# A routed FFN's bias and scale on a second engine, and weights of a quantised FFN read during the experts

## The chip, the cores and the metric

The kernel runs on one core of one Trainium2 chip, as one program. The metric is the device time of a run in microseconds (us). All data are in the device's memory (HBM) when it starts, and the output is there when it ends. Five engines work side by side and are ordered by semaphores alone: PE (TensorE, matmuls and transposes, its weight loads shown as PEld), DVE (VectorE), ACT (ScalarE), POOL (GpSimd) and SP (SyncE, which only issues DMAs here).

## The reference

A batch of 16 x 256 rows of 256 features passes through four residual stages:

```python
x = x + layer_chosen_linear(layernorm(x))   # ctx[layer_idx]: one of 16 matrices per position
x = x + experts(layernorm(x))               # 8 experts, the best one per row
x = x + attention(layernorm(x), ctx, ctx)   # 16 heads, masked
x = x + quantised_ffn(layernorm(x))         # gate, up, down in emulated NVFP4

# experts, for a row with chosen expert e and its gate probability `score`
h = gelu(x @ W1[e] + b1[e])
o = (h @ W2[e] + b2[e]) * score

# quantised_ffn: weights and activations alike
amax = max(abs(block of 16));  sc = to_fp8(min(amax / 6 * global_scale, 448));  dq = sc / global_scale
q = fp4_round(clip(block / dq, -6, 6)) * dq        # global_scale = 448 * 6 / max(abs(w)) for a weight
y = (silu(q(x) @ q(gate_w).T) * (q(x) @ q(up_w).T))  -> q -> @ q(down_w).T
```

All experts' weights have 256 x 512 and 512 x 256 entries; the three weights of the last FFN have 1024 x 256 entries each, 3 MB together.

## The kernel before, in words

The program is written engine by engine; within an engine the order of the code is the order of execution, and `wait_ge` on a semaphore is the only tie between engines. `Steps.link` (line 54 and around) lets an engine wait for its own last instruction, which it needs before it reads what it has just written. There are four stages.

**Rows to experts** (until about 143 us). The first linear layer is computed on gathered rows, the routing chosen, and each row written by an indirect DMA of POOL (`scatter`, L505) into an HBM table that is sorted by expert.

**Experts** (about 143 to 355 us). The table is read back in 10 groups of 4 tiles of 128 rows (`load_group`, L427, three groups in flight, `row[0..2]`). For tile u of group g PE does `up(u)` (L1098, x W1), after which DVE adds b1 (`hidden`, L1721), ACT applies Gelu (L690), PE transposes (L1106), ACT copies out (L694), PE does `down(u)` (L1115, hidden x W2), and DVE ends the tile in `outs(u)`: add b2 (L1727), multiply by the gate and add the row (L1730), statistics for the next layer norm (L1732, L1734). POOL writes the tile to the HBM array `x_after_ffn` (`rows_back`, L524). Within a group PE's order is up 0, 1, 2, turn 0, 1, up 3, down 0, 1, turn 2, 3, the transposes of the next group's rows (`rows_in`, L1083), down 2, 3. DVE's order is hidden 0, 1, 2, a maximum over part of the context (`context_size`, L1712), the next group's layer norm (`next_rows`, L1686 to L1689), hidden 3, outs 0, the next group's gates (`next_scores`, L1695 to L1705, which end in the factors `sco`), outs 1, 2, 3. PE's `up(2)` waits until `hidden(0)` has emptied its bank. The expert number of a tile is read into a register by `value_load` (a TENSOR_LOAD in the listings), since b1, b2, W1 and W2 are addressed with it.

**The pause, and attention** (about 355 to 620 us). When the last tile is in HBM, SP reads all rows back into `X2` (L442, nine DMAs, the first two of two tiles each) and behind them the three weights (`wraw`, L447). DVE settles from the maxima that the short form of attention may be used (`flag`), and a batch of 256 rows and 64 keys is then a step. For each batch b and half q: PE computes scores (L1210); DVE adds the mask (`masked`, L1886), subtracts the maximum (`shift`, L1891, L1894); ACT takes Exp (`exps`, L772); PE transposes (`probs_in`, L1219), ACT copies (L777), PE weighs the values (L1235), DVE divides (`divide`, L1899, L1900), PE projects (L1250), DVE adds the bias (`add_rows`, L1908), POOL adds the result to X2 (`add_rows`, L581), and DVE takes the statistics (`new_stats`, L1913), for which it waits on POOL's add. PE's `probs_in` of one half also waits for `masked` of the next. DVE works in the quantisation of the weights between these: `weight_sizes` (L1808, L1811: maxima of blocks, four parts) in batches 1 to 4, `weight_maxima` behind batch 4, scales in batch 5, inverses in 6, then eight slots of `weight_rounded` in batches 7 to 14, each behind a `weight_scaled` of POOL (L555) and a `weight_half` of ACT (L731). The maxima of the whole weights go through one PARTITION_ALL_REDUCE of POOL (L565).

**Quantised FFN** (about 620 us to the end). Before it every engine but SP counts up `s_cdone` after a `drain`, and DVE waits for all four; DVE then makes the factors of the layer norm from ACT's square root (L892, L2040 to L2042). This stage is not touched by the change.

## Time and profile before

| | |
|---|---|
| runs | 877.5, 879.84 and 882.53 us; median 879.84 us |
| the profiled execution | 877.5 us, of which the profile's span is 875.7 us |
| busy in the span | PE 651.4 us (74%), PEld 470.7 (54%), DVE 642.1 (73%), ACT 414.2 (47%), POOL 163.5 (19%) |
| mean granted TensorE clock | 0.867 of full speed |
| HBM | 39.38 MB read, 15.93 MB written |

The profile is of one execution. A timeline row gives start, duration, engine, line, operation and tiles; what stands in brackets is how long the engine had been idle before, and whose work it then waited for. "issue" is idle time in which the engine waited for nothing that the profile shows. The line numbers are those of the kernel before.

### The profile page before, as it was taken

The page shows a single profiled execution, that of the slowest core. Times are in us where ns is not written, and L with a number is a line of the kernel's source. Part 1 is how long each engine was busy: PE and PEld are TensorE (multiplying, and loading weights), DVE is VectorE, ACT ScalarE, POOL GpSimd, SP SyncE. Part 2 cuts the span into 40 slices and gives each one's busy share as a digit, 9 for nine tenths or more (in the row PEclk, how much of TensorE's full clock was granted, in tenths as well). Part 3 has the DMA queues.
Part 4 walks back from the last instruction along what each step waited for, and adds up shares of the span by engine and source line. Part 5 has one row for each costly group of instructions (what it writes and reads, how often), then busy time and mean ns, then how long its engine had stood idle before and what let it go on. Part 6 is the DMA issues. An engine that isn't in the chain of part 4 may idle for free.

```text
span 875.7 us, 14118 instructions
## 1 busy us (share of the span) xinstructions
PE 651.4 (74%) x3935; PEld 470.7 (54%) x3944; DVE 642.1 (73%) x1585; ACT 414.2 (47%) x696; POOL 163.5 (19%) x208
## 2 busy tenths in 40 slices
PE   5599871988898898468898999998245655675574
PEld 3487650555655565357777888876112332343343
DVE  5388886565666674357979888886459999899995
ACT  1343311232322232255444575655466777877773
POOL 6447652121111122201101212210000000000000
PEclk9699995999999999778988999999776778977887
DMA  8876544111211100630000000000000000000001
GB/s 324 281 245 209 208 138 122 44 51 46 57 54 54 44 24 23 196 144 1 1 0 0 1 0 0 0 1 1 3 1 1 7 18 24 24 12 12 24 24 49
DMA packets 30955, 53.97 MB, mean 62 GB/s; under 512 B 4973, under 2 KB 23806, under 8 KB 29760
## 3 DMA queue, kind: packets, MB, share of 16 engines
q1 hardware_dynamic: 24768, 39.29, 13.6%
q0 software_dynamic: 5568, 13.61, 4.5%
q10 hardware_dynamic: 576, 0.55, 0.2%
q8 instruction: 20, 0.33, 0.2%
q14 instruction: 23, 0.19, 0.1%
HBM read 39.38 MB, written 15.93 MB: 63 GB/s over the span
## 4 chain that ended last, share of the span: by engine, by line
PE 21%; DVE 20%; ACT 8%; issue 6%; DMA 1%; POOLq 1%; SPq 1%; DVEq 1%; ACTq 0%; POOL 0%
PE bank L1235 4%; PE bank L1193 4%; PE quad L1219 3%; DVE hh L2114 2%; PE bank L1250 2%; DVE ctxs L2065 2%; ACT x L899 2%; PE bank L1432 2%; DVE nS L1886 2%; DVE nM L1891 2%; DVE ctxs L2053 1%; PE quad L1210 1%; DVE nS L1894 1%; DVE x L2087 1%; ACT hqT L945 1%
## 5 line engine op out<-in xcount | busy, mean ns | idle before, releaser
L1098 PE MATMUL quad<-W1s,xts 128*128 x160 | 83.5, 660 | 20.4 <-DVE hid L1721 20.4
L1432 PE MATMUL bank<-dT,hqT 128*128 128x256 bf16 x256 | 53.3, 379 | 44.7 <-ACT hqT L945 44.7
L1115 PE MATMUL bank<-W2s,hidT 128*128 x320 | 74.1, 382 | 0.3 <-ACT hidT L694 0.3
L524 POOL DMA_INDIRECT x_after_ffn<-row,niU x40 | 39.6, 989 | 177.2 <-DVE row L1734 171.1
L690 ACT ACTIVATE hid<-hid 128x512 f32<-128x512 f32 x40 | 25.3, 632 | 97.9 <-DVE hid L1721 97.8
L1115 PEld LDWEIGHTS bank<-W2s,hidT 128*128 128x128 f32 x320 | 59.3, 190 | 15.0 <-issue 8.2
L1235 PE MATMUL bank<-nVB,nPT 128*128 128x34 f32 x512 | 63.0, 279 | 0.0
L1432 PEld LDWEIGHTS bank<-dT,hqT 128*128 128x128 bf16 x256 | 32.1, 133 | 57.0 <-ACT hqT L945 47.2
L1235 PEld LDWEIGHTS bank<-nVB,nPT 128*128 128x128 f32 x512 | 59.6, 191 | 3.7
L581 POOL TENSOR_TENSOR X<-fo,X 128x256 f32 (+1 forms) x32 | 21.8, 681 | 210.5 <-DVE fo L1908 202.1
L1098 PEld LDWEIGHTS quad<-W1s,xts 128*128 128x128 f32 x160 | 31.0, 205 | 56.0 <-issue 55.7
L777 ACT COPY nPT<-quad 128x1024 f32<-128x1024 f32 x32 | 32.5, 1015 | 57.1 <-PE quad L1219 57.1
L1721 DVE TENSOR_TENSOR hid<-quad,b1s 128x512 f32<-128x512 f32 x40 | 27.6, 689 | 40.7 <-PE quad L1098 29.4
L1219 PE MATMUL quad<-ident,nS 128*128 128x128 f32 x256 | 39.7, 305 | 18.5 <-DVE nS L1886 16.3
L2114 DVE SCALAR_TENSOR_TENSOR hh<-quad,gmx,sil 128x512 f32<-128x512 f32 x64 | 45.1, 744 | 11.0 <-ACT sil L921 7.9
L1886 DVE TENSOR_TENSOR nS<-quad,maskS 128x1024 f32<-128x1024 f32 x32 | 39.0, 1218 | 14.2 <-PE quad L1210 14.2
L1047 PE MATMUL quad<-ctxs,hid 128*128 x160 | 41.9, 416 | 4.8 <-ACT hid L640 2.0
L1219 PEld LDWEIGHTS quad<-ident,nS 128*128 128x128 f32 x256 | 33.2, 162 | 20.1 <-DVE nS L1886 15.1
L505 POOL DMA_INDIRECT rows_by_expert<-row,pi x38 | 38.2, 1004 | 28.2 <-DVE pi L1619 18.2
L498 POOL DMA_INDIRECT xg<-in_x,idxu x38 | 37.2, 979 | 27.6 <-DVE lgt L1575 11.9
L1894 DVE TENSOR_TENSOR nS<-nS,nM 128x512 f32<-128x512 f32 x64 | 41.4, 687 | 1.1
L1409 PE MATMUL quad<-uT,xqT 128*128 128x512 bf16 x128 | 37.0, 397 | 6.6 <-DVE hh L2114 5.4
(322 smaller groups left out, 1511.3 us busy)
## 6 DMA issues: line engine op xcount, KB each, us to landing
row<-rows_by_expert SPq DMA_DIRECT2D x40, 134.0 KB, 2.1
W1s<-in_ctxO SPq DMA_DIRECT2D x4, 1024.0 KB, 7.9
ctxs<-in_ctxT SPq DMA_DIRECT2D x4, 1024.0 KB
W1s<-in_W SPq DMA_DIRECT2D x8, 512.0 KB, 3.8
W2s<-in_W SPq DMA_DIRECT2D x8, 512.0 KB, 5.1
out<-yo SPq DMA_DIRECT2D x16, 256.0 KB, 2.1
X<-x_after_ffn SPq DMA_DIRECT2D x7, 516.0 KB, 8.3
b1s<-in_b SPq DMA_DIRECT2D x1, 2048.0 KB, 8.3
```

The source lines that it names most:

```text
L498: pool.indirect_dma_start(xg[g % NXG][:, u, :], None, x, bass.IndirectOffsetOnAxis(ap=idxu[:, 4 * g + u:4 * g + u + 1], axis=0)).then_inc( ...
L505: pool.indirect_dma_start(rows_d, bass.IndirectOffsetOnAxis(ap=pi[:, g % 3, u:u + 1], axis=0), row[g % 3][:, u, :], None, bounds_check=E2 ...
L524: pool.indirect_dma_start(x2_d, bass.IndirectOffsetOnAxis(ap=niU[:, h, u:u + 1], axis=0), row[h][:, u, 0:XW], None, bounds_check=NT - 1, o ...
L1047: ins = pe.matmul(quad[:, u, 0:CW], xz[g % 2][:, u, z, c, :], ctxs[:, bass.ds(ex, 1), c, :].rearrange("p o s -> p (o s)"), start=z + c == ...
L1098: ins = pe.matmul(bank[2 + u % 2][:], xt[:, u, c, :], W1s[:, bass.ds(ex, 1), c, :].rearrange("p o s -> p (o s)"), start=c == 0, stop=c == ...
L1115: ins = pe.matmul(bank[6 + u % 2][:, 0:D], hidT[:, u % 2, c, :], W2s[:, bass.ds(ex, 1), c, :].rearrange("p o s -> p (o s)"), start=c == 0, ...
L1219: ins = pe.transpose(turned[:, k, c * P:(c + 1) * P], nS[q][:, 4 * k + 2 * c:4 * k + 2 * c + 2, :].rearrange("p h s -> p (h s)"), ident[:])
L1235: ins = pe.matmul(bank[7][:, n * 2 * VW:(n + 1) * 2 * VW], nPT[q][:, k, c * P:(c + 1) * P], nVB[h][:, n, :], start=True, stop=True)
L1432: ins = pe.matmul(bank[(1, 7)[u // 2]][:, (u % 2) * D:(u % 2 + 1) * D], hqT[:, u % 2, c, :], dT[:, c, :], start=c == 0, stop=c == FT - 1)
L1886: tt(nS[q][:].rearrange("p (k m) s -> p k m s", k=4), scored.rearrange("p k (m s) -> p k m s", m=4), maskS[:, q, S - KW:S].unsqueeze(1).un ...
L1894: tt(half, half, bc(nM[q][:, HG * k:HG * k + HG], KW), ALU.subtract).then_inc(n_sub, 1)
L2114: v.scalar_tensor_tensor(hh[u // 2][:, o:o + 512], bank[4 + k][:], gmx[:, 11:12], sil[:, u % 2, k * 512:(k + 1) * 512], ALU.mult, ALU.mult ...
```

## The change

- In the experts DVE's `outs(u)` has one instruction less and no `value_load`: POOL computes `row + sco * b2[expert]` for a whole group beforehand (`rows_biased`: four multiplications of 128x256, one addition of 128x1024), and DVE multiplies PE's result by `sco` and adds that row. `outs(0)` waits for it (`s_rb`). POOL does this for the next group between its first and its second write of the present one, after `next_scores` (`s_rsc`).
- `context_size` is done in two halves of eight batches each, one ahead of the first `next_rows` and one ahead of the loop over groups.
- The three weights are read by SP behind the first three `load_group`, into a place in SBUF that is free in the experts.
- SP reads the rows of X2 from tile 4 on only when the first two tiles have landed.
- The four `weight_sizes` and `weight_maxima` stand in the pause; scales, rounding, inverses and activation scales follow in batches 2 to 5, the eight slots in batches 6 to 13, all at the place `between` (behind `keys_in`, ahead of the first `add_rows`) where before most stood `behind` (ahead of the second `add_rows`). `late` is gone: `new_stats` stands at its place in every batch.
- ACT takes the second part of the rows through the layer norm before it waits for the third part, and in batch 0 does `exps` before `queries_out`.
- POOL's `drain` at the end of the attention stage is gone, and the wait counts three.

The core of the diff (the lists of batches of ACT and POOL, the cut of the scales into parts, the semaphores and most places in SBUF are left out):

```diff
-        boundc = sb("boundc", [P, NG2 - 1])
+        boundc = sb("boundc", [P, 2])
...
-        oT = sb("oT", [P, 2, D], F32, ea)
+        oT = xts[:, 1].rearrange("p u c t -> p u (c t)")
...
+        wraw = sb("wraw", [P, 3, FT * D], F32, ec)
...
+            for n, w in enumerate((gate_w, up_w, down_w)):
+                sp.dma_start(wraw[:, n, :], w.rearrange("p t d -> p (t d)")).then_inc(s_wr, 16)
...
+                if t == 4:
+                    sp.wait_ge(s_cx[0], 16)
...
-            for n, w in enumerate((gate_w, up_w, down_w)):
-                sp.dma_start(wraw[:, n, :], w.rearrange("p t d -> p (t d)")).then_inc(s_wl, 16)
...
+            def rows_biased(g, h):
+
+                pool.wait_ge(s_xb, g * 4 + 4)
+                pool.wait_ge(s_rsc, g + 1)
                 for u in range(4):
+                    ex = pool.value_load(b_exp[0:1, bass.ds(g * 4 + u, 1)], min_val=0, max_val=E2 - 1)
+                    if u == 0:
+                        pool.sem_inc(s_idle, 1)
+                    ins = pool.tensor_tensor(oT[:, u, :], b2s[:, bass.ds(ex, 1), :].rearrange("p o s -> p (o s)"),
+                                             sco[:, 1 + h, u:u + 1].broadcast_to([P, D]), ALU.mult)
+                ins.then_inc(s_rbt, 1)
+                pool.wait_ge(s_rbt, g + 1)
+                pool.sem_inc(s_idle, 1)
+                pool.tensor_tensor(row[h][:, :, 0:D], oT, row[h][:, :, 0:D], ALU.add).then_inc(s_rb, 1)
+
+            def rows_back(g, h, us=range(4)):
+                for u in us:
                     pool.wait_ge(s_x2, g * 4 + (u + 1))
                     pool.sem_inc(s_idle, 1)
                     pool.indirect_dma_start(x2_d, bass.IndirectOffsetOnAxis(ap=niU[:, h, u:u + 1], axis=0),
                                             row[h][:, u, 0:XW], None, bounds_check=NT - 1,
                                             oob_is_err=False).then_inc(s_sc2[h], 16)
 
+            rows_biased(0, 0)
             with pool.Fori(0, NTR) as i:
                 for h in range(3):
-                    rows_back(i * 3 + h, h)
+                    rows_back(i * 3 + h, h, range(1))
+                    rows_biased(i * 3 + (h + 1), (h + 1) % 3)
+                    rows_back(i * 3 + h, h, range(1, 4))
             rows_back(NG2 - 1, 0)
...
-                with pool.Fori(0, 2) as i:
-                    batch(i * 2 + 1, p=i + 2)
-                    batch(i * 2 + 2)
                 weight_maxima()
-                batch(5, p=4)
-                batch(6)
+                batch(1, p=2)
+                batch(2)
+                batch(3, p=3)
...
-            pool.drain().then_inc(s_cdone, 1)
...
+                    if first:
+                        exps(b, 0)
                     if not last and not end:
                         queries_out(b + 1, 1 - h)
                         if b is not NB - 2:
                             rows_norm(b + 2)
-                    if not end:
+                    if not end and not first:
...
-                rows_roots(2)
-                act.activation(tscr[:], tscr[:], ACT.Exp)
                 act.wait_ge(s_nm2, 2)
                 rows_norm(1)
                 rows_out(1)
+                rows_roots(2)
+                act.activation(tscr[:], tscr[:], ACT.Exp)
                 act.wait_ge(s_nm2, 3)
                 batch(0, 0, first=True, p=1)
...
-                st.link(v.reciprocal(sco[:, 1 + h, :], sco[:, 0, :]))
+                v.reciprocal(sco[:, 1 + h, :], sco[:, 0, :]).then_inc(s_rsc, 1)
                 v.sem_inc(s_idle, 1)
 
             def experts(g, h, i, last=False):
-
-                def context_size():
-
-                    red(boundc[:, bass.ds(g, 1)], ctxs[:, bass.ds(i * 5 + (0, 2, 4)[h], 2), :, 0:S].rearrange("p b c s -> p (b c) s"),
-                        AX.XY, ALU.max, apply_absolute_value=True)
 
                 def expert(u):
                     return v.value_load(b_exp[0:1, bass.ds(g * 4 + u, 1)], min_val=0, max_val=E2 - 1)
...
                        ALU.add).then_inc(s_hb, 1)
 
                 def outs(u):
-                    ex = expert(u)
                     v.wait_ge(s_o, g * 4 + (u + 1))
-                    tt(oT[:, u % 2, :], bank[6 + u % 2][:, 0:D], b2s[:, bass.ds(ex, 1), :].rearrange("p o s -> p (o s)"),
-                       ALU.add).then_inc(s_ot, 1)
+                    if u == 0:
+                        v.wait_ge(s_rb, g + 1)
+                    v.scalar_tensor_tensor(row[h][:, u, 0:D], bank[6 + u % 2][:, 0:D], sco[:, 1 + h, u:u + 1], row[h][:, u, 0:D],
+                                           ALU.mult, ALU.add).then_inc(s_ot, 1)
                     v.wait_ge(s_ot, g * 4 + (u + 1))
-                    st.link(v.scalar_tensor_tensor(row[h][:, u, 0:D], oT[:, u % 2, :], sco[:, 1 + h, u:u + 1], row[h][:, u, 0:D],
-                                                   ALU.mult, ALU.add))
                     st.link(v.bn_stats(bst[:, 0, u, :], row[h][:, u, 0:D]))
                     v.sem_inc(s_idle, 1)
                     v.bn_aggr(row[h][:, u, D:XW], bst[:, 0, u, :]).then_inc(s_x2, 1)
...
                 hidden(1)
                 hidden(2)
                 if not last:
-                    context_size()
                     next_rows(g + 1, (h + 1) % 3, i + (h + 1) // 3)
                 hidden(3)
                 outs(0)
...
                 outs(2)
                 outs(3)
 
+            def context_size(n):
+                red(boundc[:, n:n + 1], ctxs[:, n * NB // 2:(n + 1) * NB // 2, :, 0:S].rearrange("p b c s -> p (b c) s"), AX.XY, ALU.max,
+                    apply_absolute_value=True)
+
+            context_size(0)
             next_rows(0, 0, 0)
             next_scores(0, 0)
+            context_size(1)
             with v.Fori(0, NTR) as i:
-                st.enter(i, 3 * (8 + 2 * 4))
+                st.enter(i, 3 * (7 + 4))
                 for h in range(3):
...
+                v.wait_ge(s_wr, 16 * 3)
+                weight_sizes(0, stn)
                 inverse_rows(0, stn)
+                weight_sizes(1, stn)
                 keys_in(0, 0, 0)
+                inverse_rows(1, stn)
+                weight_sizes(2, stn)
                 v.wait_ge(n_bo, 1)
                 tt(boS[:], boS[:], bank[7][:, 0:D], ALU.add).then_inc(n_fo, 1)
-                inverse_rows(1, stn)
                 masked(0, 0)
                 shift(0, 0)
                 inverse_rows(2, stn)
                 keys_in(0, 1, 1)
                 masked(0, 1)
                 shift(0, 1)
+                weight_sizes(3, stn)
+                stn.need()
+                weight_maxima()
                 masked(1, 0)
                 v.wait_ge(n_fo, 1)
-                v.wait_ge(s_wl, 16 * 5)
-
-                def batch(b, h, p, first=False, between=None, behind=None, late=()):
+
+                def batch(b, h, p, first=False, between=None):
                     divide(b - 1, 0)
                     shift(b, 0)
                     keys_in(p, b + 1, 1 - h)
...
                     add_rows(b - 1, 0, first)
                     masked(b, 1)
                     divide(b - 1, 1)
-                    for q in late or ():
-                        new_stats(b - 2, q)
-                    if late is not None:
-                        new_stats(b - 1, 0)
+                    new_stats(b - 1, 0)
                     shift(b, 1)
-                    if behind:
-                        behind()
                     add_rows(b - 1, 1, first)
                     masked(b + 1, 0)
-                    if late is not None:
-                        new_stats(b - 1, 1)
-
-                batch(1, 1, 1, first=True, behind=lambda: weight_sizes(0, stn))
-                batch(2, 0, 1, behind=lambda: weight_sizes(1, stn))
-                batch(3, 1, 2, behind=lambda: weight_sizes(2, stn))
-                batch(4, 0, 2, behind=lambda: weight_sizes(3, stn))
-                stn.need()
-                weight_maxima()
-                batch(5, 1, 3, behind=lambda: weight_scales(stn), late=None)
-                batch(6, 0, 3, late=(0, 1), between=lambda: weight_inverses(stn), behind=lambda: activation_scales(stn))
+                    new_stats(b - 1, 1)
+
+                batch(1, 1, 1, first=True)
+                batch(2, 0, 1, between=lambda: weight_scales(stn))
+                batch(3, 1, 2, between=lambda: weight_rounding(stn))
+                batch(4, 0, 2, between=lambda: weight_inverses(stn))
+                batch(5, 1, 3, between=lambda: activation_scales(stn))
                 with v.Fori(0, SLOTS // 2) as i:
                     stn.enter(i, 2 * (2 + 2 + 2))
-                    batch(i * 2 + 7, 1, i + 4, behind=lambda: weight_rounded(i * 2, stn))
-                    batch(i * 2 + 8, 0, i + 4, behind=lambda: weight_rounded(i * 2 + 1, stn))
+                    batch(i * 2 + 6, 0, i + 3, between=lambda: weight_rounded(i * 2, stn))
+                    batch(i * 2 + 7, 1, i + 4, between=lambda: weight_rounded(i * 2 + 1, stn))
                     stn.leave(SLOTS // 2)
+                batch(NB - 2, 0, NB // 2 - 1)
...
-            v.wait_ge(s_cdone, 4)
+            v.wait_ge(s_cdone, 3)
...
```

DVE in a group of the experts, before: the end of `next_scores`, then all of `outs(1)` (`oT` is a temporary, `s_o` counts PE's results).

```order
L54 REGISTER_ALU
L1705 RECIPROCAL sco<-sco 128x4 [waits s_v]
L54 REGISTER_ALU
L1716 TENSOR_LOAD b_exp [waits s_v]
L1716 ISA x2
L1727 ISA [waits s_o]
L1727 TENSOR_TENSOR oT<-bank,b2s 128x256
L1730 SCALAR_TENSOR_TENSOR row<-oT,sco,row 128x256 [waits s_ot]
L54 REGISTER_ALU
L1732 BN_STATS bst<-row 128x6 [waits s_v]
L54 REGISTER_ALU
L1734 BN_AGGR row<-bst 128x2 [waits s_v]
```

And now, the same place; the next `outs` follows directly.

```order
L1730 RECIPROCAL sco<-sco 128x4 [waits s_v]
L1748 SCALAR_TENSOR_TENSOR row<-bank,sco,row 128x256 [waits s_o]
L1751 BN_STATS bst<-row 128x6 [waits s_ot]
L54 REGISTER_ALU
L1753 BN_AGGR row<-bst 128x2 [waits s_v]
L1748 SCALAR_TENSOR_TENSOR row<-bank,sco,row 128x256 [waits s_o]
L1751 BN_STATS bst<-row 128x6 [waits s_ot]
L54 REGISTER_ALU
L1753 BN_AGGR row<-bst 128x2 [waits s_v]
```

The TENSOR_LOAD, the addition of b2 and the wait between the two are gone.

POOL in the loop over groups, before: the writes of tiles 0 to 3 of one group.

```order
L522 ISA
L524 DMA x_after_ffn<-row,niU 4096x258 [waits s_x2]
L522 REGISTER_ALU
L524 DMA x_after_ffn<-row,niU 4096x258 [waits s_x2]
L522 REGISTER_ALU
L524 DMA x_after_ffn<-row,niU 4096x258 [waits s_x2]
L522 REGISTER_ALU
L524 DMA x_after_ffn<-row,niU 4096x258 [waits s_x2]
```

And now, behind the write of tile 0 and three of the four multiplications (`xts` is where `oT` lies): the fourth, the addition, and the writes of tiles 1 and 2.

```order
L531 ISA
L531 TENSOR_LOAD b_exp
L531 ISA x2
L534 ISA
L534 TENSOR_TENSOR xts<-b2s,sco 128x256
L539 TENSOR_TENSOR row<-xts,row 128x4x256 [waits s_rbt]
L543 REGISTER_ALU
L545 DMA x_after_ffn<-row,niU 4096x258 [waits s_x2]
L543 REGISTER_ALU
L545 DMA x_after_ffn<-row,niU 4096x258 [waits s_x2]
```

Four loads, four multiplications and an addition stand between the write of tile 0 and that of tile 1.

DVE in the pause, before: from the first instruction behind the branch to the second part's statistics (`rs` and `nm` are the factors of the layer norm) and the third's first.

```order
L1916 TENSOR_REDUCE own<-ownh 128x2 [waits s_kbz]
L1791 RECIPROCAL rs<-sd 128x2 [waits s_csd,s_vn]
L1792 SCALAR_TENSOR_TENSOR nm<-X,rs 128x2 [waits s_vn]
L1880 TENSOR_TENSOR nKB<-nK,own 128x256 [waits s_cke]
L1920 TENSOR_TENSOR boS<-boS,bank 128x256 [waits s_wo]
L1791 RECIPROCAL rs<-sd 128x2 [waits s_csd]
L1792 SCALAR_TENSOR_TENSOR nm<-X,rs 128x2 [waits s_vn]
L1886 TENSOR_TENSOR nS<-quad,maskS 128x1024 [waits n_S]
L1891 TENSOR_REDUCE nM<-nS 128x16 [waits n_add]
L1894 TENSOR_TENSOR nS<-nS,nM 128x512 [waits s_vn]
L1894 TENSOR_TENSOR nS<-nS,nM 128x512
L1791 RECIPROCAL rs<-sd 128x28 [waits s_csd]
```

And now, from the same instruction on.

```order
L1947 TENSOR_REDUCE own<-ownh 128x2 [waits s_kbz]
L1832 TENSOR_REDUCE wblk<-wraw 128x64 [waits s_wr,s_vn]
L1835 TENSOR_REDUCE wblk<-wraw 128x2x16
L1815 RECIPROCAL rs<-sd 128x2 [waits s_csd]
L1816 SCALAR_TENSOR_TENSOR nm<-X,rs 128x2 [waits s_vn]
L1832 TENSOR_REDUCE wblk<-wraw 128x64
L1835 TENSOR_REDUCE wblk<-wraw 128x2x16
L1911 TENSOR_TENSOR nKB<-nK,own 128x256 [waits s_cke]
L1815 RECIPROCAL rs<-sd 128x2 [waits s_csd]
L1816 SCALAR_TENSOR_TENSOR nm<-X,rs 128x2 [waits s_vn]
L1832 TENSOR_REDUCE wblk<-wraw 128x64
L1835 TENSOR_REDUCE wblk<-wraw 128x2x16
```

Three of the four `weight_sizes` now stand ahead of the first `masked`, the first of them ahead of the factors of the first rows.

POOL from the pause on, now: the copy of the context, the all-reduce, and the first addition of attention rows.

```order
L599 COPY nCB<-ctxs 128x256 [waits n_kv]
L589 ISA
L589 ISA gmx<-gmx 128x3 [waits s_wmx]
L605 ISA [waits n_fo]
L605 TENSOR_TENSOR X<-fo,X 128x256
L599 COPY nCB<-ctxs 128x256 [waits n_kv]
L605 TENSOR_TENSOR X<-fo,X 128x256 [waits n_fo] x4
```

Before, four copies and eight additions lay ahead of the all-reduce (L565 there); now it stands right behind the second copy, and the first addition of all stands behind it.

## Rows read from the trace of the kernel before

**Rows 1.** Waits of PE, 165 to 352 us: us in total, times, longest

```profile
PE quad L1098 <- DVE hid L1721: 20.4, 9, 2.4
```

**Rows 2.** Timeline: start, us, what ran [idle before <-releaser]; the first group

```profile
152.95 6.29 PE L1098 MATMUL quad<-W1s,xts 128*128 x12
```

**Rows 3.** Timeline of PE and DVE, one group of the experts

```profile
210.50 0.42 DVE L1727 TENSOR_TENSOR oT<-bank,b2s 128x256 f32<-128x256 f32 x1 [0.57 <-issue]
210.68 3.68 PE L1098 MATMUL quad<-W1s,xts 128*128 x8
210.96 0.48 DVE L1730 SCALAR_TENSOR_TENSOR row<-oT,sco,row 128x256 f32<-128x256 f32 x1
212.82 0.42 DVE L1727 TENSOR_TENSOR oT<-bank,b2s 128x256 f32<-128x256 f32 x1 [0.59 <-issue]
215.78 0.69 DVE L1721 TENSOR_TENSOR hid<-quad,b1s 128x512 f32<-128x512 f32 x1 [1.22 <-issue]
216.71 1.98 PE L1098 MATMUL quad<-W1s,xts 128*128 x4 [2.35 <-DVE hid L1721]
219.45 1.21 DVE L1712 TENSOR_REDUCE boundc<-ctxs  x1
...
229.97 3.60 PE L1098 MATMUL quad<-W1s,xts 128*128 x8
```

**Rows 4.** Timeline, start of the last group and end of the experts

```profile
332.15 3.60 PE L1098 MATMUL quad<-W1s,xts 128*128 x8
...
355.33 0.27 PE L1143 MATMUL bank<-ident,bound 128*8 128x128 f32 x1 [2.82 <-DVE bound L1759]
```

**Rows 5.** Busy PE, PEld, DVE, ACT, POOL, then PEclk, DMA: two groups

```profile
184.60:205.40 20.80, 18.46 (x74) 12.06 (x73) 12.94 (x36) 5.78 (x11) 4.18 (x4) 0.92 0.17 48
205.40:224.70 19.30, 16.95 (x75) 11.42 (x74) 12.94 (x36) 5.77 (x11) 3.93 (x4) 1.00 0.18 51
```

**Rows 6.** Groups by form of POOL: busy us, mean ns | idle before

```profile
L524 POOL DMA_INDIRECT x_after_ffn<-row,niU x40 | 39.6, 989 | 177.2 <-DVE row L1734 171.1 <-issue 4.7 <-DMA x_after_ffn<-row,niU 1.3
L581 POOL TENSOR_TENSOR X<-fo,X 128x256 f32 x20 | 13.7, 683 | 143.5 <-DVE fo L1908 143.5
```

**Rows 7.** Timeline of the pause, ACT and DVE

```profile
373.62 0.35 ACT L722 ACTIVATE sd<-X,epsc 128x28 f32<-128x28 f32 x1 [3.23 <-DMA X<-x_after_ffn]
...
383.32 1.22 DVE L1886 TENSOR_TENSOR nS<-quad,maskS 128x1024 f32<-128x1024 f32 x1 [8.01 <-PE quad L1210]
389.10 1.23 DVE L1886 TENSOR_TENSOR nS<-quad,maskS 128x1024 f32<-128x1024 f32 x1 [1.98 <-PE quad L1210]
```

**Rows 8.** Waits of PE in 389 to 602 us

```profile
PE quad L1219 <- DVE nS L1886: 16.3, 11, 2.5
```

**Rows 9.** Timeline of DVE in the attention stage

```profile
394.91 0.42 DVE L1908 TENSOR_TENSOR fo<-bank,boS 128x256 f32<-128x256 f32 x1 [0.34 <-PE bank L1250]
398.11 0.42 DVE L1913 BATCH_NORM_STATS2 st<-X 128x6 f32<-128x256 f32 x1
400.89 1.98 DVE L1808 TENSOR_REDUCE wblk<-wraw 128x64 f32<-128x1024 f32 x1
402.80 1.00 DVE L1811 TENSOR_REDUCE wblk<-wraw 128x32 f32<-128x512 f32 x1
...
553.81 1.21 DVE L1886 TENSOR_TENSOR nS<-quad,maskS 128x1024 f32<-128x1024 f32 x1
567.02 1.21 DVE L1886 TENSOR_TENSOR nS<-quad,maskS 128x1024 f32<-128x1024 f32 x1
```

**Rows 10.** Timeline of POOL around its one all-reduce

```profile
458.79 0.38 POOL L565 PARTITION_ALL_REDUCE gmx<-gmx  x1 [5.58 <-issue]
467.61 0.63 POOL L581 TENSOR_TENSOR X<-fo,X 128x256 f32<-128x256 f32 x1 [8.43 <-issue]
```

**Rows 11.** Timeline, from the attention stage to the quantised one

```profile
622.44 0.33 ACT L892 ACTIVATE sd<-mv,epsc 128x37 f32<-128x37 f32 x1 [1.31 <-DVE mv L1782]
626.25 0.39 DVE L2040 RECIPROCAL rs<-sd 128x37 f32<-128x37 f32 x1 [3.85 <-POOLq L619]
```

82 lines of the change are left out of this document (46 added, 36 removed).

## The prediction

> **What bounds the kernel now.** I read the page first: its 40 slices show no engine full throughout, so the stages have to be read one by one. I then took the waits of PE stage by stage, the timeline of one period of each stage, and last the rows around the two joins between stages.
>
> In the experts PE waits for one thing: nine times, 20.4 us in total, `up(2)` waits for the bank that DVE's `hidden(0)` has to empty [rows 1]. In a quiet group `up(0)` starts at 210.68, the wait is 2.35 us, and the next group starts at 229.97: 19.29 us, of which 16.94 without the wait [rows 3]. DVE comes late to `hidden(0)` (215.78) because `outs(1)` to `outs(3)` follow each other every 2.32 us (210.50, 212.82), while PE does a tile in about 1.9 (the two `up` at 210.68 take 3.68). So DVE sets the period through one wait, and PE is the bound right behind it. In group 0, where no `outs` lies ahead, all three `up` run in one piece [rows 2]. The granted clock is 1.00 (2.4 GHz) in the group from 205.4 and 0.92 in the one from 184.6, which is 1.5 us longer (20.80 against 19.30); PE had stood still for over 2 us before it fell to 1.2 GHz for a stretch [rows 5]. From 152.95 to the start of the last group at 332.15 nine groups take 179.2 us, 19.9 each [rows 2, 4].
>
> In the pause DVE is idle for 8.01 us before `masked(0,1)` and 1.98 before `masked(1,0)` [rows 7]. What it waits for is PE's queries of batch 1, whose rows stand on ACT behind the root of the third part, which lands last (ACT idles 3.23 us for it).
>
> In attention a steady batch takes 13.21 us (553.81 to 567.02), with PE full; the twelve batches from 389.10 to 567.02 take 177.9 us, 14.8 each [rows 7, 9]. PE's own waits there are 16.3 us in 11 pieces, nearly all for `masked` [rows 8], and the longest fall behind the block sizes, which hold DVE 1.98 + 1.00 us at a time [rows 9].
>
> At the end of attention DVE idles 3.85 us for POOL's `drain` alone [rows 11].
>
> **Experts.** Per `outs` DVE loses the addition with its gap (210.50 to 210.96, 0.46 us) and the idle 0.57 us of the register load [rows 3]: 2.32 - 1.03 = 1.29 us, below PE's 1.9. `outs(3)` can then end some 1.4 us after PE's last `down`, and `hidden(0)`, with the 1.22 us of issue it has today, can start 2.6 us after `up(0)` does and end at 3.3; `up(1)` ends at 3.68. So the wait goes, with 0.3 us to spare, and what is late next is PE itself: 16.94 us a group. The context maximum of 1.21 us a group also leaves DVE; it lay beside PE work. Its two halves cost four times that (4.8 us) each: the first fits the load of the first rows, the second delays `hidden(0)` of group 0, at most 1.2 us, taken as 0.7.
> The waits give 20.4 - 0.7 = 19.7. Nine groups at 16.94 would be 152.5 instead of 179.2; group 0 had no wait to lose and has its own slow start (12 matmuls in 6.29 us against 3.68 + 1.98), some 1.3 us with the context maximum, so the first nine give 25.4 and the last its wait and a part at the lower clock, 2.8: together 28.2. That is the value if a PE without pauses keeps the higher clock. I take 27.5, leaving 0.7 for what is left of the wait in some groups. Ends: 15 and 29.
> POOL's part: four writes of 0.99 us (today they stand far apart), four multiplications and an addition of four times the size. From the attention additions, 0.68 us for 128x256 [rows 6], that is 5.5 us, and with 0.6 to 1.4 us for each register load 7.9 to 11; with the writes 12 to 15 us of a 16.94 us period. It starts when `next_scores` is done (about 13 us into the group) and `outs(0)` of the next wants it at 27: 14 us for 8 to 11. So `s_rb` should be there. The writes of tiles 1 to 3 come up to 8 us later; their rows are read again two groups later. A page bears on the 0.68: the Trainium skill, Perfetto Trace Analysis, GPSIMD Engine Instruction, holds such spans unreliable and wants them timed by the spacing of starts; the additions above stand alone, so no row can correct it, and only the margin, not the sum, rests on it.
> **Last outs.** PE ended at 355.33 - 2.82 = 352.51, and DVE's tail until then was 2.6 us [rows 4]; it becomes 1.4. Gain 1.2 (0 to 2).
>
> **Pause.** DVE gets three passes of 2.9 us ahead of `masked(0,1)`, and one with the maxima (3.5 us) behind it. DVE was free from 383.32 - 8.01 = 375.31; half of the three passes lies in earlier idle time while PE and ACT start up, so it is free at 375.3 + 8.7 - 4.3 = 379.7. ACT's path gets the 3.23 us of waiting and the table load behind it out of the way, 4.9 us, so PE is ready at about 379 too. `masked(0,1)` comes 3.6 us earlier, `masked(1,0)` after another 1.22 + 2.5 + 3.5 at about 387.0 to 387.5 instead of 389.10. Gain 1.6; ends: 5 (all passes hidden) and a loss of 2 (the first pass delays the first rows by its full length). First rows alone and the earlier weights change nothing here: DVE starts after POOL's memsets, and the weights have 200 us to land.
>
> **Attention.** Twelve batches at 13.2 are 158.5. To that come: the four parts of the scales in batches 2 to 5, each up to one block-size pass; `between` stands where DVE has about 1 us to spare, so I take 1.0 each, 4.1 in all (0 to 8); the eight slots, moved to the same place, 0.3 a batch for seven, 2.1 (0 to 4); stretches at the lower clock 2.5 (0 to 6). That would be 167.2.
> **A new wait.** POOL's all-reduce needs other code: 5.58 us of issue ahead of it, and 8.43 us between its end and the next addition, of which some is the wait for that addition's input [rows 10]; I take 7.5 for the code. Today this falls where no `new_stats` waits. In the new order the first load lies in the pause, but the second stands between the all-reduce and POOL's first addition, and by the listing it carries that addition's wait, so it starts only when `fo` is there (395.33 today). 7.5 us and 0.7 for the addition end 8.2 us behind `fo`; DVE is at that `new_stats` 2.8 us behind it (394.91 + 0.42 to 398.11) [rows 9]. DVE stands 5.4 us, behind it `shift(1,1)`, which ACT and PE wait for; less some slack, 5.0 us (0 if the code loads ahead of the wait, 7 at most). 172.2 instead of 177.9: gain 5.7; batches 13 and 14 about even. I take 5.5; ends: a loss of 3, a gain of 14.
>
> **Drain.** Of the 3.85 us ACT's root must still be had: 0.33 and the handover, about 0.8 after DVE's idle began (622.40) [rows 11]. Gain 3.0 (2 to 3.5).
>
> **Sum**, against the profiled execution (877.5 us, span 875.7): 27.5 + 1.2 + 1.6 + 5.5 + 3.0 = 38.8, so 838.7. That execution is the fastest of the three; the median stands 2.3 us above it, and I add half of that: **840 us**.
>
> **Rivals.**
> A: the waits go but the lower clock stays (15 in 100). For it: nine groups of 19.29 less the first one's wait would be 171.3 us and not 179.2, so some five have such a stretch of 1.5 us, and attention has them too, where PE never stands as long as 2.5 us [rows 8]. Against it: they begin right at or just behind the wait. The experts give 19.7 instead of 27.5: 848 us.
> B: no stall at the all-reduce, and `between` is free (10 in 100). For it: the 8.43 us may have begun before the input came. Gain in attention 14: 832 us.
> C: DVE is held by POOL (8 in 100). POOL's addition reads two tensors of SBUF for some 2.7 us in each group, and DVE's instructions from SBUF meet it: if one of them waits for all of it, near `hidden(0)`, most of the wait comes back. At 2 us a group the experts lose 20 of their 27.5: 860 us. For it: both engines have never worked on SBUF beside each other in this stage. Against it: in that part DVE reads PSUM, and in attention POOL's additions take 0.68 us beside a busy DVE [rows 6]. The Trainium skill, SBUF - State Buffer, Who interferes with whom, says that the pair of ports is an exclusive lock and that a VectorE instruction with two SBUF inputs, or one in a 2-port mode, blocks against such a GpSimd one for its whole length. By that the layer norm's four instructions of `next_rows` could be held and `outs` and `hidden` not; no row of this stage shows it yet.
> D: POOL sets the pace and the kernel gets slower (5 in 100). Place: `outs(0)` waits for `s_rb`, and behind it on DVE lie all `outs`, and PE's `down(2)`. The experts' gain is 19.9 minus POOL's period, ten times; with the other gains of 11.3 the kernel is slower from a period of 21 us on. That needs register loads and multiplications at 3 us each instead of 1.3 to 2.1. At 22 us: 878.8 + 21 - 11 = 889 us.
> E: PE finds another wait of the same size in the experts, as DVE's order is otherwise kept, and the all-reduce takes the rest (3 in 100): 878 us.
> The forecast itself has 59 in 100, with its own range of 832 to 849.
>
> **Numbers.** Half a per cent, 4.4 us, is about what a measurement of this kernel can tell from no change. Faster by more: forecast, A, B, C, 0.92. Within: E, 0.03. Slower: D, 0.05. The range that leaves D, E and some of C and B out is 827 to 861.
>
> **What would show it.** In the changed profile: PE's waits for `hid` near zero and groups of 17.0 us with the clock at 1.00; DVE's `outs` every 1.9 us, with PE as releaser; no DVE wait for POOL at `outs(0)`, and POOL's chain done some 3 to 6 us ahead; `masked(1,0)` about 34 us behind the end of PE's last `down` instead of 36.6 [rows 4, 7]; a DVE wait of 4 to 6 us for POOL at the first `new_stats`; steady batches of 13.2 to 13.7; the square-root step at the end of attention without POOL. Wrong it would be if groups stay above 18 us (A's clock or C or D by the releaser), or if scales at `between` make PE wait over 2 us a batch.

## The result: 821.9 us, below the predicted range

The changed kernel takes 821.86 us (median of 11 runs, 816.4 to 824.8) against 880.74 us for the kernel before (12 runs beside them). The ratio is 0.933, 95% interval 0.930 to 0.935. The forecast was 840 us with a range of 827 to 861: the direction was right, the gain of 59 us was half as large again as predicted. The profiled execution took 822.81 us.

The page of the changed kernel (busy time and share of each engine, then the granted clock in 40 slices):

```profile
span 821.1 us, 14039 instructions
PE 632.3 (77%) x3935; PEld 463.2 (56%) x3944; DVE 622.4 (76%) x1538; ACT 413.9 (50%) x696; POOL 211.2 (26%) x259
PEclk9599997799999999698999999997657887987797
```

Cut at the same instructions in both traces, the 54.6 us between the spans (875.7 and 821.1) fall into these stretches:

| stretch | before | after | gain | predicted |
|---|---|---|---|---|
| start of the experts | 152.95 | 153.10 | -0.15 | 0 |
| experts, first `up` to last `down` | 199.56 | 167.39 | 32.2 | 27.5 |
| last `down` to masked(1,0) | 36.59 | 32.17 | 4.4 | 1.2 + 1.6 |
| masked(1,0) to masked(15,0) | 205.85 | 188.41 | 17.4 | 5.5 |
| masked(15,0) to the start of the last aggregates | 25.24 | 23.89 | 1.35 | 0 |
| from there to ACT's first x | 7.00 | 5.68 | 1.3 | 3.0 |
| ACT's first x to the end | 248.55 | 250.46 | -1.9 | 0 |

**Experts.** The costliest group of PE, which in [rows 1] stood 20.4 us idle for DVE, and four windows of one group each (columns: length, busy time of each engine, granted clock, DMA):

```profile
L1123 PE MATMUL quad<-W1s,xts 128*128 x160 | 74.6, 606 | 0.2 <-issue 0.2
```

```profile
153.10:171.09 17.99, 17.83 (x74) 12.18 (x74) 13.05 (x29) 6.25 (x12) 7.98 (x10) 0.94 0.62 218
171.09:187.68 16.59, 16.59 (x74) 11.56 (x73) 10.15 (x31) 5.66 (x11) 8.97 (x10) 1.00 0.23 66
204.27:220.97 16.70, 16.66 (x74) 11.56 (x72) 10.16 (x31) 5.66 (x11) 8.74 (x10) 1.00 0.21 59
...
304.14:320.49 16.35, 16.02 (x65) 10.64 (x63) 7.14 (x16) 4.56 (x8) 7.29 (x6) 1.00 0.09 30
```

The waits are gone and PE is busy through the whole group, at the full clock in every group but the first; [rows 5] had 20.80 and 19.30 us. The timeline of one group answers to [rows 3]:

```profile
204.27 5.62 PE L1123 MATMUL quad<-W1s,xts 128*128 x12
204.47 0.48 DVE L1748 SCALAR_TENSOR_TENSOR row<-bank,sco,row 128x256 f32<-128x256 f32 x1 [0.45 <-PE bank L1140]
204.52 2.35 POOL L539 TENSOR_TENSOR row<-xts,row 128x1024 f32<-128x1024 f32 x1 [0.18 <-POOL xts L534]
206.97 0.69 DVE L1741 TENSOR_TENSOR hid<-quad,b1s 128x512 f32<-128x512 f32 x1 [1.23 <-PE quad L1123]
207.03 1.01 POOL L545 DMA_INDIRECT x_after_ffn<-row,niU  x1 [0.16 <-issue]
...
214.33 0.48 DVE L1748 SCALAR_TENSOR_TENSOR row<-bank,sco,row 128x256 f32<-128x256 f32 x1 [1.01 <-PE bank L1140]
218.16 0.61 POOL L534 TENSOR_TENSOR xts<-b2s,sco 128x256 f32<-128x256 f32 x1 [0.62 <-issue]
218.94 2.09 POOL L534 TENSOR_TENSOR xts<-b2s,sco 128x256 f32<-128x256 f32 x3 [0.17 <-issue]
```

DVE now waits for PE at `hidden(0)` and at each `outs`, where PE waited for DVE. All three `up` run in one block of 5.3 to 5.6 us. POOL's addition ends at 206.87, and `outs(0)`, which needs it, starts at 214.33 when PE's bank is there: 7.5 us of margin.

**Pause.** The rows that answer to [rows 4, 7]:

```profile
322.05 0.27 PE L1168 MATMUL bank<-ident,bound 128*8 128x128 f32 x1 [1.56 <-DVE bound L1783]
337.42 0.17 DVE L1815 RECIPROCAL rs<-sd 128x2 f32<-128x2 f32 x1 [3.25 <-ACT sd L744]
337.70 1.98 DVE L1832 TENSOR_REDUCE wblk<-wraw 128x64 f32<-128x1024 f32 x1
340.49 0.35 ACT L744 ACTIVATE sd<-X,epsc 128x28 f32<-128x28 f32 x1 [0.24 <-DMA X<-x_after_ffn]
345.37 1.22 DVE L1917 TENSOR_TENSOR nS<-quad,maskS 128x1024 f32<-128x1024 f32 x1
352.66 1.21 DVE L1917 TENSOR_TENSOR nS<-quad,maskS 128x1024 f32<-128x1024 f32 x1
```

masked(0,1) and masked(1,0) start with no idle time ahead of them. DVE stands 3.25 us for ACT's second root, and from 337.42 on it is the bound of the pause.

**Attention.** POOL's first addition behind the all-reduce, and what waited for it (timeline of the changed kernel):

```profile
352.88 0.39 POOL L589 PARTITION_ALL_REDUCE gmx<-gmx  x1 [20.43 <-DVE gmx L1841]
...
357.99 0.42 DVE L1939 TENSOR_TENSOR fo<-bank,boS 128x256 f32<-128x256 f32 x1 [0.34 <-PE bank L1275]
...
366.47 0.63 POOL L605 TENSOR_TENSOR X<-fo,X 128x256 f32<-128x256 f32 x1 [13.21 <-issue]
367.13 0.43 DVE L1944 BATCH_NORM_STATS2 st<-X 128x6 f32<-128x256 f32 x1 [5.86 <-POOL X L605]
371.53 1.97 PE L1244 MATMUL quad<-ident,nS 128*128 128x128 f32 x8 [5.61 <-DVE nS L1917]
```

The predicted stall is there (5.86 us of DVE, 5.61 of PE). Yet attention gained three times what was forecast. PE's waits for DVE there, against the 16.3 us of [rows 8]:

```profile
PE quad L1244 <- DVE nS L1917: 8.7, 6, 5.6
```

And the batches one by one, each from one masked(b,0) to the next (us; worked out from the starts of DVE's L1886 or L1917):

| batch | 1 | 2 | 3 | 4 | 5 | 6 | 7 | 8 | 9 | 10 | 11 | 12 | 13 | 14 |
|---|---|---|---|---|---|---|---|---|---|---|---|---|---|---|
| before | 14.9 | 17.0 | 14.4 | 16.7 | 15.8 | 17.9 | 13.5 | 13.2 | 13.4 | 14.4 | 13.4 | 13.2 | 13.4 | 14.5 |
| after | 17.6 | 15.5 | 12.4 | 16.4 | 12.8 | 13.2 | 12.0 | 13.4 | 12.0 | 13.4 | 12.0 | 13.4 | 12.1 | 12.0 |
| late_stats (below) | 11.4 | 13.4 | 12.4 | 14.8 | 12.8 | 13.2 | 12.0 | 13.4 | 12.0 | 13.4 | 12.0 | 13.4 | 12.1 | 12.0 |
| slots_behind (below) | 16.5 | 14.3 | 12.4 | 14.8 | 14.1 | 13.5 | 13.2 | 14.5 | 13.2 | 13.6 | 13.2 | 14.2 | 11.9 | 11.8 |

Batch 14 of the changed kernel holds no weight work and takes 12.02 us; batch 13 holds the last slot and takes 12.06. So 12.0 us is what a bare batch of this kind costs. The windows say why the batch that the prediction took for bare was not (changed kernel first, then the kernel before: the very stretch from which the 13.21 us came, the one behind it, and the slot at the end of the first):

```profile
478.10:491.53 13.43, 13.30 (x118) 11.73 (x118) 11.61 (x22) 9.27 (x19) 3.07 (x4) 1.00 0.00 0
491.53:503.56 12.03, 11.87 (x106) 10.17 (x106) 11.36 (x22) 8.03 (x17) 3.41 (x5) 1.00 0.00 0
529.04:541.07 12.03, 11.57 (x104) 9.84 (x104) 10.33 (x19) 6.36 (x14) 1.37 (x2) 1.00 0.01 2
```

```profile
553.81:567.02 13.21, 12.13 (x106) 10.32 (x105) 11.56 (x22) 8.96 (x18) 3.06 (x4) 1.00 0.00 0
567.02:580.43 13.41, 13.30 (x119) 11.47 (x118) 11.67 (x23) 8.27 (x16) 3.06 (x4) 1.00 0.01 1
```

```profile
566.14 0.63 DVE L1871 TENSOR_TENSOR wq<-wb,wblkb 128x512 f16 x2 [0.18 <-DVE wb L1869]
```

With 118 matmul records (context work for the next pair) PE is busy for 13.30 of 13.4 us, so a bare batch of this kind takes 13.4 as well, or 0.1 less; no run has one without weight work. With 106 records PE needs 12.0, and before it stood idle for 1.1 of 13.21.

**Drain.** Against [rows 11]:

```profile
564.96 2.21 DVE L1806 BATCH_NORM_AGGREGATE mv<-st 128x2 f32<-128x6 f32 x32 [0.16 <-DVE st L1944]
569.70 0.39 DVE L2070 RECIPROCAL rs<-sd 128x37 f32<-128x37 f32 x1 [2.53 <-DVEq L2065]
```

POOL is gone from the bracket, but DVE's own queue stands there now.

### The profile page after: what moved, and what is told of

It is laid out like the page before. It is cut to its first block, busy times and chain, and to the rows that moved or that the text cites. A ratio compares the mean times of both kernels' runs of the same rounds, so it can differ in the third digit from the quotient of the medians.

```text
span 821.1 us, 14039 instructions
## 1 busy us (share of the span) xinstructions
PE 632.3 (77%) x3935; PEld 463.2 (56%) x3944; DVE 622.4 (76%) x1538; ACT 413.9 (50%) x696; POOL 211.2 (26%) x259
## 3 DMA queue, kind: packets, MB, share of 16 engines
q1 hardware_dynamic: 24768, 39.29, 14.5%
## 4 chain that ended last, share of the span: by engine, by line
DVE 22%; PE 21%; issue 8%; ACT 7%; DVEq 1%; POOL 0%; ACTq 0%; DMA 0%; POOLq 0%
PE bank L1260 4%; PE quad L1244 3%; DVE hh L2144 3%; PE bank L1275 2%; PE bank L1457 2%; DVE ctxs L2095 2%; DVE nS L1917 2%; DVE nM L1922 2%; ACT x L924 2%; DVE ctxs L2083 2%; DVE nS L1925 2%; PE quad L1235 1%; PE quad L1425 1%; DVE x L2117 1%; PE quad L1434 1%
## 5 line engine op out<-in xcount | busy, mean ns | idle before, releaser
L1123 PE MATMUL quad<-W1s,xts 128*128 x160 | 74.6, 606 | 0.2 <-issue 0.2
L605 POOL TENSOR_TENSOR X<-fo,X 128x256 f32<-128x256 f32 (+1 forms) x32 | 21.8, 683 | 166.9 <-DVE fo L1939 153.7
L712 ACT ACTIVATE hid<-hid 128x512 f32<-128x512 f32 x40 | 25.3, 633 | 75.5 <-DVE hid L1741 75.5
L1123 PEld LDWEIGHTS quad<-W1s,xts 128*128 128x128 f32 x160 | 29.5, 193 | 32.7 <-issue 32.0
L1244 PE MATMUL quad<-ident,nS 128*128 128x128 f32 x256 | 37.2, 292 | 11.3 <-DVE nS L1917 10.1
L946 ACT ACTIVATE sil<-quad,gmx 128x512 f32<-128x512 f32 x64 | 40.6, 684 | 4.1 <-PE quad L1425 2.3
L794 ACT ACTIVATE nS<-nS 128x512 f32<-128x512 f32 x64 | 37.0, 628 | 9.1 <-DVE nS L1925 6.3
```

What stands on the lines that cost most here:

```text
L946: act.activation(sil[:, u % 2, k * 512:(k + 1) * 512], bank[2 + k][:], ACT.Silu, scale=gmx[:, 8:9]).then_inc(s_sil, 1)
L1123: ins = pe.matmul(bank[2 + u % 2][:], xt[:, u, c, :], W1s[:, bass.ds(ex, 1), c, :].rearrange("p o s -> p (o s)"), start=c == 0, stop=c == ...
L1244: ins = pe.transpose(turned[:, k, c * P:(c + 1) * P], nS[q][:, 4 * k + 2 * c:4 * k + 2 * c + 2, :].rearrange("p h s -> p (h s)"), ident[:])
```

## The experiments

Fifteen runs, measured on four occasions, each beside its own runs of the kernel before (medians 879.8 to 881.3 us). Each ratio is to those, and times of two occasions are compared by their ratios.

**1. The experts' part alone.** The kernel before with `rows_biased`, the one-instruction `outs` and the two `context_size` calls, nothing else.

```diff
-                rows_back(i * 3 + h, h)
+                rows_back(i * 3 + h, h, range(1))
+                rows_biased(i * 3 + (h + 1), (h + 1) % 3)
+                rows_back(i * 3 + h, h, range(1, 4))
...
+                    v.scalar_tensor_tensor(row[h][:, u, 0:D], bank[6 + u % 2][:, 0:D], sco[:, 1 + h, u:u + 1], row[h][:, u, 0:D],
+                                           ALU.mult, ALU.add).then_inc(s_ot, 1)
```

> The kernel before with the experts' part of the change alone (POOL's biased rows, `outs` in one instruction, the context maximum outside the loop); pause, attention and drain as before. Theory 1, the parts are independent: the experts take 167.4 us from the first `up` to the last `down` as in the changed kernel (199.6 before), the tail 1.35 us, and attention from masked(1,0) to masked(15,0) stays at 205.9 us; about 844 to 847 us. Theory 2, a part of the 17.4 us that attention gained comes with the experts (the clock that PE is granted later depends on how it worked before): attention is then 4 us or more shorter here too, below 842 us.

846.0 us, ratio 0.961 (0.957 to 0.965), span 843.0. Attention takes 205.97 us (205.85 before), each batch within 0.1 us of its value before. The experts' part gains 32.7 us of span alone, and attention is as long as before. What attention gained has to be found in attention.

**2. The place of the weight work.** Three runs; in the first batches 3 and 4 and the second slot of the loop change alike.

```diff
-batch(2, 0, 1, between=lambda: weight_scales(stn))
+batch(2, 0, 1, behind=lambda: weight_scales(stn))
...
-batch(i * 2 + 6, 0, i + 3, between=lambda: weight_rounded(i * 2, stn))
+batch(i * 2 + 6, 0, i + 3, behind=lambda: weight_rounded(i * 2, stn))
```

> The changed kernel with the scales of batches 2 to 4 and the eight slots of weights put back behind `shift(b,1)`; the activation scales of batch 5 stay where they are, and the block sizes stay in the pause. Theory 1, the place itself is worth something (DVE's work ahead of `add_rows` lies beside PE work, behind `shift(b,1)` it delays masked(b+1,0)): attention from masked(1,0) to masked(15,0) takes 195 to 198 us instead of 188.4, about 829 to 832 us. Theory 2, the place is worth nothing or costs a little, as predicted, and the gain is the block sizes' leaving: attention 186 to 190 us, 820 to 823 us.

The second is made from the kernel before:

```diff
                     if between:
                         between()
+                    if behind:
+                        behind()
                     add_rows(b - 1, 0, first)
...
                     if behind:
-                        behind()
+                        pass
```

> The kernel before with one edit: all weight work of attention (block sizes in batches 1 to 4, scales in 5 and 6, slots in 7 to 14) moved from behind `shift(b,1)` to ahead of `add_rows(b-1,0)`. Theory 1 (the place is worth something): attention from masked(1,0) to masked(15,0) falls from 205.9 to 190 to 198 us, and DVE's nS waits of PE (16.3 us) mostly go; 866 to 872 us. Theory 2 (the place is worth nothing, the gain is the sizes' leaving): 203 to 208 us in attention, 876 to 882 us.

869.3 us (ratio 0.986) and 923.7 us (1.047): both lose over 40 us, which no theory had. One waiting row of each (place_behind, ACT, 430 to 560 us; before_between, DVE, 350 to 640 us) tells why:

```profile
ACT wb L753 <- DVE wq L1902: 31.5, 7, 4.5
```

```profile
DVE wb L1868 <- ACT wb L731: 34.7, 8, 4.3
```

A slot goes POOL, ACT, DVE through one buffer. Moved on DVE alone, it comes 4 to 5 us after ACT wants to go on, or 4 us before ACT has it, once per slot, and ACT or DVE stands in the middle of its attention work. So these two runs do not price the place. In batches 1 to 4, where only DVE works, place_behind takes 16.6, 14.4, 13.7 and 17.1, in all 61.8 against 61.9 us. That does not price the place of the scales either: these four batches hold the stall of experiment 4, and with the same code in them other runs take 58.0 to 64.2 us.

For the slots the third run keeps the handshake one batch deep (slots 1 to 7 follow behind `shift(b,1)` in batches 6 to 12):

```diff
-batch(5, 1, 3, between=lambda: activation_scales(stn))
+batch(5, 1, 3, between=lambda: activation_scales(stn), behind=lambda: weight_rounded(0, stn))
```

> The changed kernel with the eight weight slots of DVE put behind `shift(b,1)`, one batch earlier than now (batches 5 to 12), so that the handshake with ACT and POOL stays one batch deep as in the kernel before; all else as changed. Theory 1, the bare batch takes 12.0 us without and 13.4 with context work, and a slot behind `shift(b,1)` adds 1.2 to 1.4 us to the batches without context work only, as in the kernel before: 5 to 6 us more, 826 to 829 us. Theory 2, the place does not matter and the batches of the kernel before were longer for another reason: 820 to 824 us.

824.4 us, ratio 0.938 (0.934 to 0.942), between the two theories. In the profiled executions batches 5 to 12 sum to 109.6 against 102.4 us: 7.2 more for eight slots. It is 1.2 to 1.3 in batches 5, 7, 9 and 11, 0.3 or less in 6 and 10, and 1.1 and 0.8 in 8 and 12, which ran at a granted clock of 0.88. The 102.4 us are the same within 0.1 in the changed kernel and in every run below that is made from it. The total hides 3.9 us of the 7.2, since batches 1, 2 and 4 were shorter in this execution, and 2.0 more in the last stage. The place is worth 0.9 us a slot.

**3. Block sizes.** The kernel before, with `weight_sizes` of batches 1 to 4 at the other place (one of four lines).

```diff
-batch(2, 0, 1, behind=lambda: weight_sizes(1, stn))
+batch(2, 0, 1, between=lambda: weight_sizes(1, stn))
```

> The kernel before with its four passes of block sizes (batches 1 to 4) ahead of `add_rows(b-1,0)` and not behind `shift(b,1)`; scales and slots stay where they were. In the kernel before batches 1 to 4 take 14.9, 17.0, 14.4 and 16.7 us, against 12.0 and 13.4 bare. Theory 1, no place in a batch hides 3 us of DVE: the four batches keep at least 9 of their 12 us more, 876 to 882 us in all. Theory 2, about 1 us each is hidden there and the lower clock of batches 2 and 4 goes: 4 to 6 us less, 873 to 876 us.

877.7 us, ratio 0.996 (0.995 to 0.998). Batches 1 to 4 of the profiled execution take 16.1, 16.5, 14.7 and 16.4, in all 63.7 (63.1 before) against 50.8 bare. This execution was the slowest of eleven (883.05 us); before_between, which has the passes at the same place, takes 60.5 us for the four. So a pass of 3 us is hidden at neither place, and 10 to 13 us of these batches go only when the passes leave them. In all the kernel is 0.4% faster; whether that is the 2.6 us of before_between stays open.

**4. The stall.**

```diff
+                    if late:
+                        new_stats(b - 2, 0)
+                        new_stats(b - 2, 1)
-                    new_stats(b - 1, 0)
+                    if not first:
+                        new_stats(b - 1, 0)
...
-batch(2, 0, 1, between=lambda: weight_scales(stn))
+batch(2, 0, 1, between=lambda: weight_scales(stn), late=True)
```

> The changed kernel with the two row statistics of batch 0 taken from batch 1 to batch 2, so that DVE does not wait for POOL's first addition behind the all-reduce. Theory 1, the stall is the wait alone: batch 1 falls from 17.6 to about 12.5 us and batch 2 from 15.5 to 13.5 to 14.5; 814 to 817 us. Theory 2, POOL's code loading holds something else just as long (the `fo` buffer, or the scales of batch 2, which wait for the all-reduce): batches 1 and 2 together stay above 31 us, 820 to 823 us.

813.7 us, ratio 0.923 (0.920 to 0.926). Attention falls from 188.4 to 178.4: 10 us, not 6. And the other way round, one small instruction more:

```diff
                 weight_maxima()
+                pool.tensor_tensor(X2[:, 0, 0:1], X2[:, 0, 0:1], X2[:, 0, 0:1], ALU.add)
                 batch(1, p=2)
```

> The changed kernel with one more POOL instruction, an addition of one column that waits for nothing, right behind the all-reduce. In the changed kernel POOL's first addition starts 7.6 us after its input (358.83 to 366.47), and 13.2 us after the all-reduce. Theory 1, POOL starts to load the code for additions only when the first such instruction has its input: the small addition takes the load at once, starts some 7 to 8 us behind the all-reduce (360 to 361.5), the first real addition follows directly, DVE's stall falls from 5.9 to 0 to 1.5 us, and about 4 to 9 us of the 10 that the stall costs come back: 812 to 818 us. Theory 2, the code needs 13 us from the end of the all-reduce: the small addition starts at about 366, nothing changes, 820 to 823 us.

813.5 us, ratio 0.925 (0.921 to 0.929), attention 178.5. POOL's timeline of late_stats and then of pool_touch:

```profile
352.34 0.39 POOL L589 PARTITION_ALL_REDUCE gmx<-gmx  x1 [20.29 <-DVE gmx L1841]
364.89 0.63 POOL L605 TENSOR_TENSOR X<-fo,X 128x256 f32<-128x256 f32 x1 [12.16 <-issue]
```

```profile
353.25 0.39 POOL L589 PARTITION_ALL_REDUCE gmx<-gmx  x1 [20.53 <-DVE gmx L1842]
360.58 0.18 POOL L620 TENSOR_TENSOR X<-X 128x1 f32<-128x1 f32 x1 [6.94 <-issue]
360.74 0.63 POOL L605 TENSOR_TENSOR X<-fo,X 128x256 f32<-128x256 f32 x1
```

The small addition waits for nothing and starts 6.94 us behind the all-reduce; the real one follows at once, 6 us earlier than in the changed kernel. In late_stats the first addition starts 7.07 us behind the end of `fo`, its input, and in the changed kernel 8.05 (358.42 to 366.47; the 358.83 in the expectation is a misreading). So the 7 to 8 us begin when the first addition's input is there, not when the all-reduce ends. The Trainium skill (GPSIMD Engine Reference, Instruction dispatch) says that the first call of a freshly loaded POOL kernel pays a code load of about 6 us, with no instruction in the profile to show it; these traces have 6.9 to 8.1 us of it.

Why 10 us and not 5.9: the clock. Batches 1, 2 and 4 of the changed kernel, then batches 1 and 2 of pool_touch:

```profile
352.66:370.26 17.60, 13.23 (x117) 11.39 (x116) 10.07 (x17) 7.79 (x17) 1.36 (x3) 0.90 0.01 1
370.26:385.76 15.50, 14.23 (x102) 12.26 (x102) 11.68 (x25) 8.41 (x18) 1.45 (x3) 0.78 0.00 1
...
398.16:414.60 16.44, 14.98 (x118) 13.41 (x118) 12.97 (x21) 8.54 (x18) 1.48 (x3) 0.90 0.00 0
```

```profile
353.03:364.60 11.57, 11.54 (x104) 9.82 (x103) 9.91 (x17) 7.62 (x17) 1.52 (x4) 1.00 0.01 2
364.60:377.80 13.20, 13.14 (x117) 11.57 (x116) 11.68 (x24) 8.44 (x18) 1.40 (x3) 1.00 0.00 1
```

Behind its 5.6 us of standing PE works at 1.2 GHz for a part of batches 1 and 2: over the two it is busy 2.8 us longer for as many matmuls and idle 5.6, which is the 8.3 us between them (33.1 against 24.8). The other 1.6 us are batch 4 at a clock of 0.90. That part does not belong to the stall alone. late_no_drain (experiment 8), which has no stall, has it too:

```profile
390.08:406.25 16.17, 14.71 (x118) 13.14 (x118) 13.00 (x21) 8.55 (x19) 1.46 (x3) 0.89 0.00 1
```

slots_behind has the stall and takes 14.8 us for batch 4 at a clock of 1.00, like the five other profiles without the stall. How much comes differs between executions. Batches 1 and 2 take 30.8 to 33.1 us in six profiles with the stall and unchanged code, and 24.7 to 25.3 in the six without it. Batches 1 to 4 sum to 58.0 (slots_behind), 60.6 to 60.7 (three), 61.9 (the changed kernel) and 64.2 (roots_first), against 51.9 to 52.1 (53.8 in late_no_drain). So in batches 1 and 2 the stall costs 6 to 8 us, of which PE stands idle for 4.6 to 5.6; by the ratios of the whole kernel it is 7 to 9.

**5. A stall put back into the experts.** One more maximum over half the context ahead of `hidden(0)` in groups 1, 4 and 7.

```diff
+                if h == 1:
+                    context_size(0)
                 hidden(0)
```

> The changed kernel with one more maximum over half of the context (4.8 us of DVE, the result is the same) ahead of `hidden(0)` in three of the ten groups of the experts. PE must then wait 3.0 to 3.5 us for `hidden(0)` in each of the three. Theory 1, a pause of PE costs more than itself, since the clock granted behind it is 1.2 GHz for a stretch: each such group with the next one costs 4.5 to 5.5 us more than 33.2, together 13 to 17 us; 835 to 839 us, and the profile's clock in those windows falls below 0.95. Theory 2, only the pause counts: 9 to 10.5 us, 831 to 832 us.

837.0 us, ratio 0.952 (0.947 to 0.957): 15 us more by the medians, 17 by the ratios, theory 1. The windows of the three groups and the wait's row:

```profile
170.93:190.71 19.78, 16.66 (x74) 11.57 (x73) 14.28 (x32) 5.63 (x11) 9.05 (x10) 1.00 0.19 55
...
224.09:245.33 21.24, 18.19 (x73) 12.15 (x72) 14.27 (x32) 5.63 (x11) 8.80 (x10) 0.92 0.15 46
278.66:299.93 21.27, 18.21 (x74) 12.16 (x73) 14.28 (x32) 5.63 (x11) 8.80 (x10) 0.92 0.15 45
```

```profile
PE quad L1123 <- DVE hid L1745: 9.2, 3, 3.1
```

Same wait, 3.1 us each; one group loses just that, two lose 1.5 us more at a clock of 0.92. The three lose 12.3 us against groups of 16.65. Another 2.8 us came between the last `down` and masked(1,0), and attention was 1.2 us shorter.

**6. The context maximum.** Back in the loop, beside the changed kernel (context_in_loop) and beside late statistics (late_context).

```diff
                 if not last:
+                    context_size()
                     next_rows(g + 1, (h + 1) % 3, i + (h + 1) // 3)
...
-            context_size(0)
             next_rows(0, 0, 0)
             next_scores(0, 0)
-            context_size(1)
```

> The changed kernel with the context maximum back in the experts' loop (1.21 us of DVE a group between `hidden(2)` and `next_rows`, as before) and not in two halves ahead of it. Theory 1, it lies beside PE work: groups stay at 16.6 us, no wait of PE for `hid`, and only group 0 changes (0 to 1 us less): 820 to 823 us. Theory 2, DVE has less room than it seems and the maximum has to be out for the wait to go: groups of 17.2 to 18 us, 828 us or more.

818.0 us, ratio 0.928 (0.924 to 0.931). Groups stay at 16.6 us and PE has no wait: the loop had room for it. The median came out below both theories' ranges, so it was measured again with more runs, on one chip with late_stats_5:

> The version with late statistics, with the context maximum back in the experts' loop. Its own run beside the changed kernel stood 3.9 us below it with overlapping intervals. Theory 1, that was chance (the clock of the pause and of the last stage differs between executions by about 2 us each): 812.5 to 815 us, as the version without. Theory 2, the two halves ahead of the loop cost their time: the first fits no load and the second delays group 0, 3 to 4 us less, 809.5 to 811 us.

> The changed kernel with the statistics of batch 0 taken in batch 2, measured again beside the two versions that build on it. 813 to 815 us.

809.5 us, ratio 0.921 (0.918 to 0.925), against 814.4 us, 0.925 (0.922 to 0.927). The intervals overlap. Between the two spans lie 3.7 us. The time up to group 0 has 0.6 of them, group 0 itself 0.4 (17.59 against 17.97), the way from the last aggregates to rs2 0.6, and the last stage 2.4 (249.35 against 251.75, from rs2 on); the rest took 0.3 back. In the last stage the same code runs, and PE comes to 2.4 GHz later in late_stats_5: 16 to 24 us behind rs2 the granted clock is 0.82, against 0.99. That the maxima ahead of the loop cost the 0.4 us is not shown, since context_in_loop, which has none there either, takes 18.53 us for group 0. Whether the 2.4 belong to the kernel or to chance stays open too.

**7. The pause.** ACT's order back (roots_first), and SyncE's wait for the first rows out (rows_together).

```diff
                 rows_roots(1)
+                rows_roots(2)
+                act.activation(tscr[:], tscr[:], ACT.Exp)
                 act.wait_ge(s_nm2, 2)
                 rows_norm(1)
                 rows_out(1)
-                rows_roots(2)
-                act.activation(tscr[:], tscr[:], ACT.Exp)
```

> The changed kernel with ACT's root of the third part of the rows and its table load put back ahead of the normalisation of batch 1, as before. ACT then waits for the part that lands last (340.49) before it makes batch 1's rows (now 337.82). Theory 1, this order decides the pause together with the passes: masked(0,1) starts 3.5 to 5 us later than 24.9 us behind the last `down`, and masked(1,0) by 3 to 5 us too; 825 to 827 us. Theory 2, DVE's passes set the pause by themselves and the order of ACT hides behind them: less than 1.5 us, 821 to 823 us.

825.7 us, ratio 0.936 (0.932 to 0.940). Behind PE's `bound` matmul masked(0,1) starts 27.8 us later instead of 23.3, DVE idles 2.65 us for PE ahead of it, and masked(1,0) is 4.5 us late as well. But 1.8 us of it stand ahead of masked(0,0) already, as they do in context_in_loop, which has the new order (masked(1,0) 33.2 us behind `bound`, against 35.1 here and 30.6 in the changed kernel; the clock from the first root to the second is 0.58 there and 0.73 in the changed kernel). So the order is worth 2.0 to 4.5 us of the pause in the profiled executions; in the whole kernel the interval overlaps that of the changed one.

```diff
-                if t == 4:
-                    sp.wait_ge(s_cx[0], 16)
```

> The changed kernel without SyncE's wait for the first rows: the third part of the rows is issued right behind the first two. Theory 1, the first rows come no later, DVE and ACT start when POOL's memsets are done (7.2 us behind the last `down`), and nothing changes: 820 to 823 us. Theory 2, the third part's transfers delay the first rows: ACT's first root, now 7.2 us behind the last `down`, comes 1 to 3 us later, and the pause with it: 823 to 825 us.

823.9 us, ratio 0.933 (0.928 to 0.939), masked(0,0) 18.5 us behind the `bound` matmul against 18.8. First rows alone change nothing.

**8. Behind attention.** DVE's `drain` taken away on top of late statistics, and then the rs2 step moved into the branch of attention.

```diff
-            v.drain().then_inc(s_cdone, 1)
-            v.wait_ge(s_cdone, 3)
+            v.wait_ge(s_cdone, 2)
```

> The changed kernel with the statistics of batch 0 taken in batch 2 and without DVE's own `drain` at the end of attention (the step behind it waits for the drains of PE and ACT and for ACT's root). Theory: DVE's drain was what stood behind POOL's, so rs2 starts 0.5 us behind the aggregate instead of 2.5, ACT's first x stands then behind its table load: 1.4 to 1.8 us less than with the late statistics alone (813.7), 811 to 813 us. Rival: another engine's drain ends at the same time, nothing is gained, 813 to 815 us.

> The version with late statistics, without DVE's drain, and with DVE's step behind attention (rs2, nm2) moved into the branch of attention, ahead of the branch's end, where it waits for ACT's root and for the drains of PE and ACT as before. Theory 1, the 2.1 us between the aggregate and rs2, in which DVE waits for nothing that the profile shows, are the way out of the branch: rs2 starts 0.4 to 0.6 us behind the aggregate's end, ACT's first x follows its table load, 1.0 to 1.5 us less than with late statistics alone, 812 to 813.5 us. Theory 2, it is the drain of PE or ACT: rs2 stays 2.0 us or more behind.

812.6 us, ratio 0.924 (0.920 to 0.928), and 810.7 us, 0.921 (0.918 to 0.923). The rs2 step of each:

```profile
560.99 0.39 DVE L2074 RECIPROCAL rs<-sd 128x37 f32<-128x37 f32 x1 [2.11 <-issue]
```

```profile
558.37 0.39 DVE L2018 RECIPROCAL rs<-sd 128x37 f32<-128x37 f32 x1 [1.13 <-PEq L1407]
```

Without DVE's drain 2.1 of the 2.5 us stay, the rival's case. Inside the branch 1.1 are left, now for PE's queue. So 0.6 to 1 us was the way out of the branch, which no row names, and the rest stands at PE's drain. It is no sharper than that, because the same wait is 1.71 and 1.73 us in context_in_loop and late_context, which keep DVE's drain. From the aggregates' start to ACT's x it is 4.28 us against 5.68. late_stats, pool_touch, late_context, late_no_drain and root_inside all beat both kernels, the changed one by 1% (ratios 0.921 to 0.925 against 0.933); their intervals overlap with each other.

## Why the prediction was wrong

**The step that failed: the base of a batch.** The span fell by 54.6 us and not by the 38.8 of the sum, and 11.9 of these 15.8 us are attention's. The sum took 13.21 us, "with PE full", from [rows 9] as the price of a batch and added the slots and scales on top. That batch already held slot 5, and PE was not full in it (12.13 of 13.21). A bare batch takes 12.0 or 13.4 us in turn. Twelve of them are 152.4, not 158.5, and batches 13 and 14, called about even, gained 3.9, because before they held slots behind `shift(b,1)` too. That is 10.0 of the 11.9 us. A window over the stretch would have shown it; two starts alone do not.

**Scales and slots at `between`.** Taken as 4.1 + 2.1 us. The scales cost 2.0 (batches 1 to 5 of pool_touch sum to 64.8 against 62.8 bare), the slots nothing (12.06 us with one in batch 13, 12.02 without in batch 14; with context work PE is busy throughout). The step said DVE has about 1 us to spare ahead of `add_rows`; it has at least the 1.4 us of a slot's four instructions. At `behind` the same slot costs 0.9.

**The stall.** The mechanism held in each piece: the second code load behind the all-reduce, carried by the addition's wait, 8.05 us from the end of `fo` to the addition (7.5 taken), 5.86 us of DVE (5.4). The sizes of the two terms together did not: 5.0 + 2.5 of lower clock were taken, 10 is what late_stats gives back against the profiled execution, 1.6 of it in batch 4. With the right base, 152.4 + 2.0 + 0 + 10 = 164.4 us for the twelve batches; measured 164.3. This sum has to close, as its last terms are differences between the same traces; only the base is measured apart from them.

**Experts.** The mechanism was right, the term too small: 27.5 against 32.2. 16.94 us was a group less its wait; but when the wait goes, the three `up` become one block of 5.31 us where 3.60 and 1.98 stood, so a group takes 16.6. The first nine (153.10 to 304.14) take 151.0 against 153.8 summed, the last gave 4.0 instead of 2.8, and the 0.7 held back for remaining waits was not needed: 2.8 + 1.2 + 0.7 = 4.7. That a PE without pauses keeps the higher clock was right, and experiment 5 shows its price from the other side.

**Last outs and pause.** 1.2 us came out as said. The pause gave 3.2 instead of 1.6. masked(0,1) came 5.9 us earlier behind the last `down`, not 3.6 + 1.2, since more of the passes lay in idle time than the half assumed (from the last `down` to masked(0,1) DVE stood 18.6 us in four pieces before, and 6.4 in two now); the step from there to masked(1,0) took 7.29 us, 7.2 predicted. ACT's order is one cause of it, by 2.0 to 4.5 us. That the first rows' wait changes nothing was right. Earlier weights were said to change nothing, with 200 us to land; they did not bound the passes, but no run put them back, nor the new place of ACT's `exps` in batch 0.

**Drain.** 1.3 instead of 3.0: only ACT's root was counted as next. DVE's way out of its branch and PE's drain were not.

**What no term held.** Between masked(15,0) and the last aggregates 1.35 us went, with the granted clock at 1.00 there against 0.93 before; no run isolates it.

**The rivals.** A fell: behind the first group the clock is 1.00 in every group. B was nearest in time (832), for half its reason: `between` is free for the slots, but the stall is there. C fell: `outs` beside POOL's addition takes 0.48 us, as it does alone. The rule of the Trainium skill weighed there (SBUF - State Buffer, Who interferes with whom) cleared `outs` and `hidden`, and the trace agrees: `hidden` takes 0.69 us beside POOL's instructions too. The layer norm that it would hold (`xn`, from 210.96 in the group above) never runs beside one, so that half is untested. D fell: POOL's chain is 5.05 us of arithmetic with 0.17 us for a register load, where 0.6 to 1.4 was feared. The last stage's 1.9 us stood in no rival; from rs2 on, the 17 profiled executions fall on two levels, 249.4 to 249.7 us (nine, the kernel before among them) and 251.1 to 251.8 (eight, the changed one among them), and nothing in the runs says what picks one.

## What to carry to other kernels

Before a stretch is used as the bare price of a step, list what it holds and compare PE's busy time with its length: a base that already contains the item moved is counted twice. Price a wait by the clock behind it as well as by its length. When work is handed through one buffer over three engines, its place on one of them cannot be moved alone: about 4 us of waiting a slot here.

## What was not expected of the hardware

POOL's change of code after an all-reduce starts only when the next instruction of the other kind has its input: that instruction starts 8.05 us behind it in the changed kernel, 7.07 in late_stats, and 6.94 behind the all-reduce itself when an instruction without a wait stands there. A one-column addition of 0.18 us gave back 9.9 us of attention in the profiled execution, and 7 us of the whole kernel by the ratios. And in batches 1 and 2 a stop of PE of 5.6 us cost 2.8 us more than itself by the clock (1.5 to 2.9 over the executions), while stops of 3.1 us cost 0 or 1.5 us more.
